# A token mixer with routed experts: the router's logits of the hidden rows move from a stage of their own into the mixing loop

**Profiler page.** How to read it: one execution, slowest core, us unless ns; L and a number is a source line. 1 busy time by engine, 2 the same in 40 slices (tenths; PEclk the granted TensorE clock), 3 DMA queues, 4 the chain that set the end, 5 groups by cost and what they waited for, 6 DMA issues and landing times. The chain is left out here.

```text
span 656.3 us, 13068 instructions
## 1 busy us (share of the span) xinstructions
PE 577.8 (88%) x3533; PEld 385.6 (59%) x3534; DVE 441.8 (67%) x1128; ACT 225.4 (34%) x421; POOL 206.7 (31%) x283
## 2 busy tenths in 40 slices
PE   3989999999999999988999977881269999999992
PEld 2856777776666666654996544440126655665661
DVE  2758888888888888876405999988824544444541
ACT  1424555555555555544221000001013333333330
POOL 4472222222222222221001222320524555455431
PEclk9989999999999999998557999996669999999997
DMA  9212211121221221111011233320011222221210
GB/s 251 67 34 66 63 48 56 58 64 64 64 64 64 64 64 64 32 33 32 21 38 38 82 116 103 114 69 25 0 48 51 64 61 63 61 59 59 62 46 0
DMA packets 32422, 39.90 MB, mean 61 GB/s; under 512 B 7202, under 2 KB 23843, under 8 KB 32400
## 3 DMA queue, kind: packets, MB, share of 16 engines
q1 hardware_dynamic: 22348, 25.01, 12.5%
q0 software_dynamic: 3744, 9.34, 4.9%
q10 hardware_dynamic: 6308, 5.28, 2.8%
HBM read 30.92 MB, written 9.59 MB: 62 GB/s over the span
## 5 line engine op out<-in xcount | busy, mean ns | idle before, releaser
L494 PE MATMUL banks<-proj,xnT_h 128*128 128x512 f16 x384 | 114.6, 380 | 1.5 <-DVE early L1154 1.5
L475 PE MATMUL banks<-early 128*128 128x256 f16 x768 | 88.5, 276 | 2.8 <-DVE wo_l L979 2.3
L475 PEld LDWEIGHTS banks<-early 128*128 128x128 f16 x768 | 75.8, 99 | 12.6 <-DVE wo_l L979 2.6
L494 PE MATMUL banks<-proj,xnT_l 128*128 128x512 f16 x192 | 72.8, 379 | 0.0
L1737 POOL DMA_INDIRECT out<-proj,vo x39 | 39.6, 1016 | 82.1 <-DVE vo L1563 73.1
L1546 DVE TENSOR_TENSOR vo<-banks,vo 128x256 f16<-128x256 f32 x39 | 16.6, 425 | 66.0 <-ACT vo L926 64.3
L1663 POOL TENSOR_TENSOR w1l<-stage,w1h 128x512 f32 (+1 forms) x16 | 18.9, 1182 | 131.0 <-ACT w1h L827 131.0
L494 PEld LDWEIGHTS banks<-proj,xnT_h 128*128 128x128 f16 x384 | 37.6, 98 | 37.7 <-DVE early L1154 1.8
L926 ACT ACTIVATE vo<-banks 128x256 f16<-128x256 f32 x39 | 15.0, 384 | 128.2 <-PE banks L675 115.7
L708 PE MATMUL banks<-w2h,vo 128*128 x312 | 57.5, 273 | 1.2 <-DVE proj L1561 1.2
L688 PE MATMUL banks<-w1h,vo 128*128 x156 | 55.0, 394 | 3.1 <-ACT vo L932 2.1
(11 more groups left out here) (258 smaller groups left out, 1292.5 us busy)
## 6 DMA issues: line engine op xcount, KB each, us to landing
early<-in_x SPq DMA_DIRECT2D x16, 512.0 KB, 3.4
stage<-in_W SPq DMA_DIRECT2D x32, 256.0 KB, 2.8
early<-lam_by_chunk SPq DMA_DIRECT2D x32, 132.0 KB
token_rows<-rows ACTq DMA_DIRECT2D x16, 129.0 KB, 2.8
token_rows<-rows ACTq DMA_DIRECT2D x16, 112.9 KB, 2.2
vo<-in_tok_W ACTq DMA_DIRECT2D x2, 512.0 KB, 7.2
early<-lam_by_head SPq DMA_DIRECT2D x16, 64.0 KB
vo<-token_rows,vo POOLq DMA_INDIRECT x39
```

The costliest lines, as they stand in the source:

```text
L475: last = mm(bank(2 + j, D), x_[:, k, at:at + P], w[:, KG * half + k, :], start=(half == 0 and k == 0 and x_ is gT_h and w is wtok_h), stop ...
L494: last = mm(dst, a, c, start=(i == 0), stop=(i == n - 1))
```

**Timings so far.**

- median of 3 runs: 653.72 us (653.28 to 659.53)
- profiled execution, its own time: 658.05 us
- its span: 656.3 us
- TensorE busy, of the span: 577.8 us (88%)
- VectorE busy, of the span: 441.8 us (67%)
- logit products (L590), first and last start: 312.2 and 348.8 us
- granted TensorE clock, 320 to 350 us: 0.50
- granted TensorE clock, 360 to 440 us: 1.00

**Computes.**

```python
h = tokens(x)                           # patches, normalised, times tok_W; 16 x 255 rows of 256
h = h + mixer(layernorm(h))             # per head: decayed running sum of v, normalised; times W_o
r = layernorm(h)
logits = (r @ w_red) @ normalised(wg).T # 8 experts
o = expert[argmax(logits)](r) * max(softmax(logits))
out = h + o
```

**Modification.** Each token tile is now turned inside the mixing loop, two tiles ahead (the first two before it), into bank 5 or 7; ScalarE copies it to `hT`. Its logit products add to columns 256 to 263 of the same bank that mixing fills, between the two mixing products. The logit columns of `rows` are cleared at the start, and the stretch of logit products ahead of mixing is gone. One filler product a tile is left in mixing where there were two, and 48 in place of 32 ahead of it. TensorE's loop over pairs is written out, and ScalarE's row stores are interleaved with the new copies, after its copy of the states.

```diff
-GATE_FILL = 4
+GATE_FILL = 6
...
-            def transpose_h(h):
-                if h >= 2:
-                    pe.wait_ge(s["ht_copied"], h - 1)
-                for j in range(2):
-                    for c in range(DC):
-                        last = tr(bank(5 + h % 2)[:, j * D + c * P:j * D + c * P + P],
-                                  rows[:, 2 * h + j, 2 + c * P:2 + c * P + P], ident[:])
+            def transpose_h(t):
+                if t >= 2:
+                    pe.wait_ge(s["ht_copied"], t - 1)
+                for c in range(DC):
+                    last = tr(bank((5, 7)[t % 2])[:, c * P:c * P + P], rows[:, t, 2 + c * P:2 + c * P + P], ident[:])
                 last.then_inc(s["ht_ready"], 1)
-            def hidden_logits(h):
...
+            def hidden_logits(t):
+                pe.wait_ge(s["ht_copied"], t + 1)
+                for c in range(DC):
+                    mm(bank(2 + t % 2)[:, D:MIXC], hT[:, t % 4, c * P:c * P + P], wrg[:, c, :], start=False, stop=False)
...
-            for h in range(B):
-                hidden_logits(h)
-                if h + 2 < B:
-                    transpose_h(h + 2)
             project_out(B - 1)
+            pe.wait_ge(s["h_done"], TILES)
+            pe.wait_ge(s["u_done"], B)
+            transpose_h(0)
             with pe.Fori(0, GATE_FILL):
                 keep_busy(8)
...
                 mm(bank(2 + k % 2, MIXC), wbd[:, k, :], vo[:, t, :], start=True, stop=False)
+                hidden_logits(t)
...
                 for k in range(4):
-                    keep_busy(2)
+                    keep_busy(1)
                     mix(p, k)
                     if ahead:
                         chunk_end(p + 1, k)
+                    if 4 * p + k + 2 < TILES:
+                        transpose_h(4 * p + k + 2)
...
-            pair(0)
-            with pe.Fori(1, PAIRS - 1) as p:
-                pair(p)
-            pair(PAIRS - 1, ahead=False)
+            for p in range(PAIRS):
+                pair(p, ahead=p < PAIRS - 1)
...
+            def keep_hT(t, w):
+                act.wait_ge(s["ht_ready"], t + 1)
+                if not (isinstance(t, int) and t < 4):
+                    act.wait_ge(s["out_ready"], t - 3)
+                af(hT[:, w, :], bank((5, 7)[w % 2], D), ACT.Copy).then_inc(s["ht_copied"], 1)
...
-            with act.Fori(1, PAIRS) as p:
+            with act.Fori(1, PAIRS - 1) as p:
+                keep_ends(p)
+                keep_hT(4 * p + 1, 1)
                 store_rows(2 * p - 1, 0)
-                keep_ends(p)
+                keep_hT(4 * p + 2, 2)
                 store_rows(2 * p - 1, 1)
+                keep_hT(4 * p + 3, 3)
                 store_rows(2 * p, 0)
+                keep_hT(4 * p + 4, 0)
                 store_rows(2 * p, 1)
...
+            clear(rows[:, :, ROWC:ROWT])
```

More of the change, by code:

```diff
@@ L201, in build @@
         qst = sb("qst", [P, 2 * P])
-        hT = early[:, 1536:3584].rearrange("p (w f) -> p w f", w=4)
+        hT = early[:, 1536:2560].rearrange("p (w f) -> p w f", w=4)
         lst = sb("lst", [P, MIXC])
@@ L279, in build @@
             lam_in_0 lam_in_1 lam_in_2 lam_in_3 lam_used wsum_ready ends_ready es_ready l_ready l_copied out_ready h2_done h2_steps rstd2_ready
-            ht_ready ht_copied hg_ready hg_done lg_scaled lam_head_in q_done
+            ht_ready ht_copied lg_scaled lam_head_in q_done
             r_steps r_args r_exp oh_ready counts route_ready slot_ids_ready experts_ready in_slot_ready ids_ready places_ready found_ready table_in bias_split bias_done
@@ L573, in _ @@
             step(B - 1, ahead=0)
-            def transpose_h(h):
-                if h >= 2:
-                    pe.wait_ge(s["ht_copied"], h - 1)
-                for j in range(2):
-                    for c in range(DC):
-                        last = tr(bank(5 + h % 2)[:, j * D + c * P:j * D + c * P + P],
-                                  rows[:, 2 * h + j, 2 + c * P:2 + c * P + P], ident[:])
-                last.then_inc(s["ht_ready"], 1)
-            def hidden_logits(h):
[L586 to L598, removed]
+            def transpose_h(t):
[3 more added lines that the diff above has]
+                    last = tr(bank((5, 7)[t % 2])[:, c * P:c * P + P], rows[:, t, 2 + c * P:2 + c * P + P], ident[:])
+                last.then_inc(s["ht_ready"], 1)
+            def hidden_logits(t):
+                pe.wait_ge(s["ht_copied"], t + 1)
+                for c in range(DC):
+                    mm(bank(2 + t % 2)[:, D:MIXC], hT[:, t % 4, c * P:c * P + P], wrg[:, c, :], start=False, stop=False)
             pe.wait_ge(s["sp_done"], TILES)
@@ L645, in _ @@
             pe.wait_ge(s["vo_copied"], TILES)
-            pe.wait_ge(s["hg_done"], 1)
-            pe.wait_ge(s["u_done"], B)
+            transpose_h(1)
             for k in range(4):
                 chunk_end(0, k)
-            pair(0)
-            with pe.Fori(1, PAIRS - 1) as p:
-                pair(p)
-            pair(PAIRS - 1, ahead=False)
+            for p in range(PAIRS):
+                pair(p, ahead=p < PAIRS - 1)
             pe.wait_ge(s["oh_ready"], 1)
@@ L868, in _ @@
             step(B - 1, ahead=0)
[L870 to L877, removed]
             act.wait_ge(s["gate_args"], 1)
@@ L881, in _ @@
             af(late["eb"], late["eb"], ACT.Exp).then_inc(s["gate_exp"], 1)
-            keep_hT(4)
-            keep_hT(5)
             split_v(B - 1)
[L885 to L889, removed]
             keep_vo(B - 1)
@@ L904, in store_rows @@
                                   ).then_inc(s["table_in"], 16)
+            keep_hT(0, 0)
+            keep_hT(1, 1)
             keep_ends(0)
+            keep_hT(2, 2)
+            keep_hT(3, 3)
             store_rows(0, 0)
+            keep_hT(4, 0)
             store_rows(0, 1)
-            with act.Fori(1, PAIRS) as p:
+            with act.Fori(1, PAIRS - 1) as p:
+                keep_ends(p)
+                keep_hT(4 * p + 1, 1)
                 store_rows(2 * p - 1, 0)
-                keep_ends(p)
+                keep_hT(4 * p + 2, 2)
                 store_rows(2 * p - 1, 1)
+                keep_hT(4 * p + 3, 3)
                 store_rows(2 * p, 0)
+                keep_hT(4 * p + 4, 0)
                 store_rows(2 * p, 1)
+            keep_ends(PAIRS - 1)
+            for k in range(1, 4):
+                keep_hT(TILES - 4 + k, k)
+                if k < 3:
+                    store_rows(B - 3, k - 1)
+            store_rows(B - 2, 0)
+            store_rows(B - 2, 1)
             store_rows(B - 1, 0)
@@ L1290, in _ @@
             dve.wait_ge(s["bias_done"], 1)
+            dve.wait_ge(s["misc_in"], 16)
             split_xn(0)
@@ L1412, in _ @@
             dve.wait_ge(s["consts2"], 1)
-            dve.wait_ge(s["hg_done"], 1)
             for t in range(5):
```

**Outcome.** The kernel now needs 3.2% less time.

The changed kernel takes 633.88 us (median of 4 runs, 633.04 to 634.65), the kernel before 653.72 us (653.28 to 659.53). The ratio is 0.968, with a 95% interval of 0.963 to 0.972: faster by 19.8 us. In further rounds the kernel before had medians of 656.26 us (13 runs) and 654.71 us (7 runs), and single runs from 651.9 to 658.0. In these 20 runs the time goes with the mean granted TensorE clock: 651.9 to 654.7 us at 0.932 to 0.934, 656.1 to 658.0 us at 0.927 to 0.929.

The account below looks back on a forecast made before the run. The prediction took TensorE's queue ahead of mixing as the bound there, and VectorE as the pace of mixing. It summed 653.7 - 22.3 (earlier state products) + 0.6 = 632 us, range 625 to 641.

Parts of the forecast that it names:

- first state products of mixing: TensorE at the start of mixing: start near 337.6 us in place of 359.86, 22.3 us earlier.
- The last output product: TensorE ahead of mixing: starts once v is split, at about 322 us rather than 348.96, and takes 2.6 us.
- The 48 fillers: TensorE ahead of mixing: filler grows from 32 to 48 products, 8.47 x 1.5 = 12.7 us at most.
- what sets the new start: Ahead of mixing: TensorE's filler ends near 337.6 us; VectorE's five scans, from near 328 us, end about then and hide.
- Mixing was allowed to grow by 0 to 3 us: Mixing loop: the moved work costs 0 to 0.1 us a tile, 0 to 3 us in all.
- The room for the moved work: Mixing loop: TensorE's 2.3 us a tile with turns and logits stays under VectorE's 2.86.
- VectorE's pace: Mixing loop: VectorE sets the pace, 14 tiles in 40 us, 2.86 us each.
- TensorE's tile: Mixing loop: about 2.0 us, less one filler (0.27), plus turns and logits (about 0.57 at full clock): 2.3 us.
- The strongest way to slower: Mixing: thin eight-column products halve TensorE's clock, tile about 4.5 us, 53 us back, about 684 us; slower by over 1% 0.08.

**Why the prediction was right.**

The main cause: turning the token tiles and multiplying them with the router matrix used to be a stretch of its own, from about 312 to 349 us, in TensorE's queue ahead of the last output product and of mixing, and VectorE idled 26.3 us at its end for the logits. With the stretch gone, mixing starts 24.7 us earlier. The kernel before with that stretch taken out and nothing put in its place measured 635.12 us, 21.1 us less than the kernel before in the same rounds (ratio 0.967); the changed kernel measured 633.88 us, 19.8 us less (0.968).

- **TensorE's first state products of mixing were forecast 22.3 us earlier; they came 25.4 us earlier (334.48 us in place of 359.86), and the first addition 24.7 us earlier.** The mechanism held, and two terms were too long. The last output product started at 320.83 us, not 322: ScalarE, free of the copies, made its part of the split of v at 316.74 us in place of 321.90. The 48 fillers took 10.56 us and not 12.7, which was the time of 32 at a partly halved clock (0.78 from 350 to 360 us) times 1.5.
- **The forecast put TensorE's filler as what sets the new start, with VectorE's scans hidden behind it. That step missed.** With 32 fillers in place of 48 the first addition started at 338.8 us, as with 48 (338.7), and TensorE waited 2.6 us for the scans. VectorE itself idles 7.94 us until the decays come back from DRAM at 328.7 us; that wait and the scans behind it now end last. TensorE's last product for the first addition ended at 338.07 us, only 0.6 us ahead of that addition, so the sum did not show the error.
- **Mixing was allowed to grow by 0 to 3 us, for the moved work less one filler a tile, since VectorE sets the pace there.** That held: it grew by 0.9 us, from 80.1 to 81.0 us between the first and the last addition. All of it lies in the last four tiles, where a tile takes up to 2.0 us in place of 1.62 because VectorE has no scans left to hide TensorE's longer chain. It is a balance: the changed kernel without the moved work takes 78.5 us there, and with it and two fillers a tile 83.2.
- **The room for the moved work was read as twice what it is.** VectorE's pace was put at 2.86 us a tile, from 14 scans counted in 40 us; in the middle of mixing its additions come every 2.78 us. TensorE's tile was put at 2.3 us and takes 2.51, of which the turn and the logit products are 0.66 us, not 0.57. So 0.27 us a tile were free, not 0.56. It was still enough: the middle of mixing (20 tiles) takes 55.7 us with the moved work and 55.6 without.
- **The strongest way to slower was that the thin products pull TensorE to half clock through mixing.** It did not happen: the granted clock was 1.00 from 340 to 420 us, and still 1.00 with no filler product in mixing at all (632.08 us).
- **The total: 632 us forecast, 633.88 us measured.** The forecast lowered the median of before by 21.7 us, the medians moved by 19.8 and the two traces by 25.3, so by the traces that it was read from the sum was 3.6 us short. The traced execution of before was 4.3 us longer than its median, and runs of that kernel scatter from 651.9 to 659.5 us; where its faster runs save those microseconds is open but for 1.5 us in the experts' rows. So the closeness of 1.9 us is partly luck of the medians.

The Trainium skill, in Perfetto Trace Analysis, section Optimization Strategy, says that where the most-contended engine changes over time, interleaving those regimes may improve performance. This case's trace agrees: a stretch that filled TensorE while VectorE idled 26.3 us was put into one that VectorE paces, and it came to cost about 2.5 us there.

**What to carry to other kernels.**

Before shortening a stage, look whether its engine is the one that the next stage waits for, and whether another stage has room on that engine: here work that cost over 20 us in a stretch of its own cost 2 or 3 in a loop that another engine paces. Look for that cost where the loop ends, once the pacing engine runs out of work. Size the new start by every chain that ends there, the transfers too, because once the longest wait is gone the next one sets the time. Try anew, by measurement, each product that only keeps the clock up whenever the work around it changes: here the change's fillers alone made the old kernel 3.5 us slower, some of its runs about 10, and the new loop needs none.

**What the hardware showed that was not expected.**

The same eight-column products and turns ran at 1.2 GHz in their own stretch (granted clock 0.50 from 320 to 350 us, with TensorE's row full in the profile, 30 us of 30) and at 2.4 GHz among the mixing products (1.00 from 340 to 420 us, with that row less full, 74.8 us of 80). The first window is of the kernel before, the second of the kernel after:

```profile
320.00:350.00 30.00, 30.00 (x147) 29.67 (x148) 2.33 (x6) 7.56 (x13) 0.00 (x0) 0.50 0.12 32
```

```profile
340.00:420.00 80.00, 74.82 (x385) 56.59 (x384) 73.93 (x237) 13.09 (x36) 23.28 (x31) 1.00 0.32 101
```

The Trainium skill, in TensorE: Matmul & The Clock Gate, section What's actually happening, names these two levels and says that the throttled one is the default and that activity releases it. The two levels agree with this case. In the stretch, however, TensorE's row showed no gap for 30 us and the clock stayed at 0.50; there the measurement decides.

In the old kernel with one filler a tile in place of two and 48 ahead of mixing in place of 32, the clock fell to 0.50 from about 408 to 442 us, after some 40 us of mixing at 1.00 with the same work in each tile. In the four tiles before the fall TensorE had idled 0.5 to 1.1 us each. That was one traced execution of 665.51 us; three of ten runs took 665 us or more and the other seven 658 to 662. So the clock can fall in some executions and not in others, and a single run does not show that a filler is superfluous.
